# Two token tiles per statistics instruction, head sums inside a product, final rows summed on TensorE, an early gelu table load

## The chip, the core and the metric

The kernel runs on one core of one Trainium2 chip. TensorE (PE) multiplies, VectorE (DVE) and ScalarE (ACT) work on its results in PSUM and on SBUF, GpSimd (POOL) works on SBUF and issues the indirect transfers, SyncE (SP) issues the others. The engines run their own instruction streams in order and meet at semaphores. The metric is the device time of one execution in microseconds; lower is better.

## The reference

2048 tokens of 128 features pass through two residual blocks. Each block takes the normalised tokens and adds the normalised result. Cut to what matters (B = 4 sequences of 512, H = 8 heads, 8 experts, the two best per token):

```python
# block 1, on the normalised x
a = tanh(einsum('ble,hde->blhd', emb, Wa_w) + Wa_b)
bg = einsum('ble,hde->blhd', emb, Wb_w) + Wb_b
hs = scan(lambda h, ab: ab[0] * h + ab[1])            # along the sequence
Dx = emb @ D_w.T + D_b
out = _ln((einsum('blhd,hkd->blhk', hs, C_w) + C_b) * Dx, hn_g, hn_b)   # per head and token
sum_heads = (Dx + einsum('h,blhd->bld', head_w, out)) / nH
z = sum_heads @ Wout_w.T + Wout_b
u = z + _ln(z, norm_g, norm_b)
h_out = u + (gelu(u @ ffn1_w.T + ffn1_b) @ ffn2_w.T + ffn2_b)
attn = h_out @ proj_w.T + proj_b
# block 2, on the normalised x + _layernorm(attn)
shared = new_gelu(xf @ Wfc_s + bfc_s) @ Wproj_s + bproj_s
gate = normalised softmax weights of the two best of the 8 experts
routed = sum over e of (new_gelu(xf @ Wfc[e] + bfc[e]) @ Wproj[e] + bproj[e]) * gate[:, e:e+1]
x = x + _layernorm(shared + routed)
```

## The kernel before

The tokens go through in four chunks `c`, one sequence each, as four tiles `t` of 128 tokens (T = 4, P = 128, L = 512). One list of steps, ORDER, is written out by hand or by a planner; every engine walks through the whole list and runs its own part of each step. Thus the list alone sets each engine's order, and semaphores do the rest.

A chunk's first block goes: `x_stats` and `x_norm` (statistics and normalising), `x_turn` (transposes), then for each head `h` `gate_a` and `gate_b` (three products each, ACT adds the biases and the tanh, DVE scans in `gate_b`), `out` (product with C, DVE multiplies with dx), `turn` (PE transposes the head's result into PSUM, DVE takes statistics of each token tile). `h_var` makes the variance of heads 0 to 5 and then of 6 and 7 (PARTS), POOL raises it to -0.5; `h_pack` packs rstd and mean for a transpose, `h_turn`; `scale` multiplies each head and sums the heads: POOL adds some into `acc`, DVE adds those listed in OWN into the first of them and at the end adds that to `acc`. `z` is the product with Wout and its statistics, `u`, `u_turn`, `ffn_up` (gelu on ACT), `ffn_down`, `proj`, `attention` (statistics, residual) follow. Then comes the second block: `x1_norm`, `x1_turn`, `route`, `rank`, `place`, the shared expert `sh_up` and `sh_down`, and `deal`, in which POOL scatters the token rows to expert lists in DRAM. `slots` makes tables of 39 blocks of 128 rows; `b_load`, `b_turn`, `b_up`, `b_down`, `b_out` process the blocks `s`; blocks 17 to 38 can start only after chunk 3 has been dealt, and alternate between two sets of PSUM banks.

At the end `fin_add`, `fin_sum` and `fin_out`: SP loads the two expert rows of each token (`z_both`, which lies in o_t), POOL adds the shared expert's rows `sh` for chunks 0 and 1, DVE adds the parts into `f_t`, takes statistics, POOL makes rstd, ACT (chunks 0 to 2) or DVE (chunk 3) normalises, DVE adds the residual and SP stores.

`stats` is the helper for all other statistics: four `bn_stats` of 128 elements, each of which leaves count, mean and sum of squared deviations for the even and for the odd elements, and four `bn_aggr` that join the two halves into mean and variance. `rstd` on POOL takes such a variance, adds EPS and raises to -0.5.

## Time and profile before

| what | us |
|---|---|
| median of 3 runs | 359.72 (359.4 to 363.74) |
| profiled execution, its own time | 356.65 |
| its span, first to last instruction | 354.8 |
| PE busy / DVE busy / POOL busy / ACT busy | 275.0 / 237.1 / 193.5 / 184.4 |

Busy times are the union of an engine's instructions in the profiled execution. The profiled time holds 1.85 us outside the span. The rows further down show parts of this one execution.

### The profile page before, as it was taken

The numbers are of one execution on the slowest core, as the hardware profiler recorded it, in microseconds if no ns is written. First come the engines' busy times: TensorE is split into PE (matmuls) and PEld (weight loads), VectorE is DVE, ScalarE is ACT, GpSimd is POOL, SyncE is SP. The second block draws the span as 40 slices with busy tenths as digits, with TensorE's granted clock in tenths as the row PEclk, the third lists the DMA queues.
The fourth block names the chain that finished last, engine by engine and source line by source line (L and its number), as shares of the span: only waits on it lengthen the run. The fifth ranks groups of instructions, "written<-read, shape, count | busy, mean of one in ns | idle before, by whom it ended". The sixth has DMA issues, their size and how long they took to land.

```text
span 354.8 us, 5944 instructions
## 1 busy us (share of the span) xinstructions
PE 275.0 (77%) x1544; PEld 205.4 (58%) x1544; DVE 237.1 (67%) x813; ACT 184.4 (52%) x416; POOL 193.5 (55%) x226
## 2 busy tenths in 40 slices
...
GB/s 209 217 331 407 391 198 1 1 2 1 0 2 30 31 0 2 0 0 2 111 107 78 44 45 32 16 52 179 92 90 53 189 185 202 162 218 36 237 47 72
DMA packets 23219, 36.11 MB, mean 102 GB/s; under 512 B 3614, under 2 KB 13186, under 8 KB 23058
## 3 DMA queue, kind: packets, MB, share of 16 engines
q1 hardware_dynamic: 20914, 31.49, 28.2%
...
## 4 chain that ended last, share of the span: by engine, by line
PE 33%; DVE 28%; POOL 13%; issue 10%; DMA 7%; ACT 6%; SPq 1%; DVEq 0%; ACTq 0%; POOLq 0%
DVE o_t L1045 6%; PE ps L847 6%; PE ps L867 4%; DVE o_t L1118 4%; PE ps L812 3%; POOL rs_h L561 3%; PE ps L685 3%; PE ps L756 3%; PE ps L647 3%; DVE st_h L1129 2%; DMA xs<-x_rows 2%; POOL x_rows L608 2%; DVE o_t L1051 2%; PE ps L641 2%; DVE tok L1051 2%
## 5 line engine op out<-in xcount | busy, mean ns | idle before, releaser
L617 POOL DMA_INDIRECT y_rows<-b_y,xs x39 | 38.9, 998 | 32.2 <-ACT b_y L1019 27.8
L1011 ACT ACTIVATE b_g<-ps,par 128x128 f32<-128x128 f32 x156 | 44.4, 369 | 15.9 <-PE ps L847 15.8
L1118 DVE TENSOR_TENSOR_SCAN o_t<-a_t,b_t 128x512 f32<-128x512 f32 x32 | 41.8, 1312 | 6.9 <-ACT b_t L948 6.9
L867 PE MATMUL ps<-e_dn,b_g 128*128 x312 | 42.1, 278 | 1.9 <-ACT b_g L1011 0.7
L847 PE MATMUL ps<-bx,w_raw 128*128 128x128 f32 x312 | 42.6, 280 | 0.7 <-ACT b_g L1011 0.6
L1045 DVE TENSOR_TENSOR b_yb<-ps,bdn 128x128 f32<-128x128 f32 x39 | 11.3, 290 | 47.3 <-PE ps L867 47.0
L867 PEld LDWEIGHTS ps<-e_dn,b_g 128*128 128x128 f32 x312 | 38.4, 191 | 3.9 <-issue 3.5
L685 PE MATMUL ps<-o_t,w_nat 128*128 128x512 f32 x64 | 34.7, 624 | 7.4 <-DVE o_t L1051 7.2
L847 PEld LDWEIGHTS ps<-bx,w_raw 128*128 128x128 f32 x312 | 38.9, 194 | 2.5 <-issue 1.7
L641 PE MATMUL ps<-xT_hi,w_hi 128*128 128x512 f32 x72 | 35.7, 496 | 4.8 <-DVE xT_lo L1045 1.6
L944 ACT ACTIVATE a_t<-ps,par 128x512 f32<-128x512 f32 x32 | 22.0, 687 | 33.4 <-PE ps L643 29.4
L561 POOL TENSOR_TENSOR rs_h<-ve_h,mhalf 128x24 f32<-128x24 f32 (+1 forms) x8 | 25.0, 3126 | 24.2 <-DVE ve_h L1051 24.1
L608 POOL DMA_INDIRECT x_rows<-xrow,place_u x24 | 25.2, 1050 | 18.5 <-issue 11.8
L1129 DVE BATCH_NORM_STATS2 st_h<-ps 128x6 f32<-128x128 f32 x128 | 28.2, 282 | 9.2 <-PE ps L647 9.2
L571 POOL TENSOR_TENSOR acc<-acc,o_t 128x512 f32<-128x512 f32 x19 | 26.8, 1411 | 10.9 <-DVE o_t L1045 9.5
L948 ACT ACTIVATE b_t<-ps,par 128x512 f32<-128x512 f32 x32 | 22.1, 689 | 19.9 <-PE ps L643 19.7
L642 PE MATMUL ps<-xT_hi,w_lo 128*128 128x512 f32 x72 | 29.5, 410 | 0.0
L643 PE MATMUL ps<-xT_lo,w_hi 128*128 128x512 f32 x72 | 29.4, 408 | 0.0
L1019 ACT ACTIVATE b_y<-b_yb,xs 128x128 f32<-128x128 f32 x39 | 15.6, 402 | 17.9 <-DMA y_rows<-b_y,xs 9.0
L1051 DVE SCALAR_TENSOR_TENSOR o_t<-ps,par,dx 128x512 f32<-128x512 f32 x32 | 23.5, 735 | 1.1 <-PE ps L685 1.0
L647 PEld LDWEIGHTS ps<-con,o_t 128*128 128x128 f32 x132 | 16.0, 140 | 11.3 <-issue 6.4
L641 PEld LDWEIGHTS ps<-xT_hi,w_hi 128*128 128x128 f32 x72 | 14.1, 196 | 14.5 <-issue 3.7
...
## 6 DMA issues: line engine op xcount, KB each, us to landing
...
```

Of the source, the lines that this page charges most:

```text
L561: nc.gpsimd.tensor_tensor(out=rs_h[:, half], in0=ve_h[:, half], in1=mhalf[:, half], op=ALU.pow).then_inc(rstd_h, 1)
L608: nc.gpsimd.indirect_dma_start(out=x_rows, out_offset=bass.IndirectOffsetOnAxis(ap=place_u[:, beside(c), k, t:t + 1], axis=0), in_=xrows[b ...
L617: nc.gpsimd.indirect_dma_start(out=y_rows, out_offset=bass.IndirectOffsetOnAxis(ap=xs[:, s % XS, E:E + 1].bitcast(u32), axis=0), in_=b_y[: ...
L641: nc.tensor.matmul(dst, w_hi[:, w, :], x_hi, start=True, stop=False)
L685: nc.tensor.matmul(pc[:, :], w_nat[:, NATIVE_AT["c", h, 0], :], o_t[:, c % 2, h, :], start=True, stop=True).then_inc(c_mm, 1)
L847: ins = nc.tensor.matmul(u_bank(s)[:, tile(j)], w_up[:, s % US, tile(j)], bx[:, s % 2, :], start=True, stop=True)
L867: ins = nc.tensor.matmul(dst, b_g[:, s % 2, tile(j)], e_dn[:, bass.ds(e * F + j, 1), :], start=(j == 0), stop=(j == F - 1))
L1011: nc.scalar.activation(b_g[:, s % 2, tile(j)], u_bank(s)[:, tile(j)], ACT.Gelu_apprx_tanh, bias=par[:, bass.ds(e * F + (FC_B + F + j), 1)] ...
L1045: return nc.vector.tensor_tensor(out=dst, in0=a, in1=b, op=op)
L1051: return nc.vector.scalar_tensor_tensor(out=dst, in0=a, scalar=s, in1=b, op0=op0, op1=op1)
L1118: nc.vector.tensor_tensor_scan(out=o_t[:, c % 2, h, :], data0=a_t[:, h % 2, :], data1=b_t[:, h % 2, :], initial=0.0, op0=ALU.mult, op1=ALU ...
L1129: ins = nc.vector.bn_stats(out=st_h[:, h0 * T + t * (h1 - h0) + h - h0, :], in_=pt[:, tile(t)])
```

## The change

Four things, and a new ORDER. The steps are the same, apart from their places in the list.

Statistics: one `bn_stats` now reads two neighbouring tiles, element by element in turns (`"p (z e) -> p e z"`), so its even half is one tile and its odd half the other. Two instructions do what four did, all `bn_aggr` are gone, and mean and sum of squares stand in columns 1 and 2 of three. `rstd` divides by P itself. In `h_var` DVE has nothing left to do: POOL waits for the statistics of the heads and scales before its power. `h_pack` writes two copies with one instruction, twice.

Heads: `scale` no longer adds DVE's sum to `acc`; `z` multiplies both with Wout into the same PSUM bank, DVE's sum first. The scan that overwrites DVE's sum two chunks later waits for that product.

Final rows: PE sums `sh` and the two expert rows with products by the identity into four banks (`fins`). Between them stand STIR = 12 products of `bias_row` into a bank that nobody reads. Statistics and normalising read those banks; `f_t`, `res`, `mv_o`, `rs_o` and `nm_o` have a place for each chunk.

Gelu: at the end of `u_turn` ACT runs a gelu on one column into `early`, which nobody reads.

```diff
+STIR = 12
...
-    x_stats:0 x_norm:0 bias_sum weights:0 weights:1 weights:2 x_turn:0 dx:0 selectors weights:3 weights:4 gate_a:0:0
...
+    x_stats:0 x_norm:0 weights:0 weights:1 weights:2 x_turn:0 dx:0 weights:3 selectors gate_a:0:0 gate_b:0:0
...
-        st_i = sb("st_i", [P, T, 6])
-        mv_i = sb("mv_i", [P, T, 2])
...
+        mv_i = sb("mv_i", [P, T, 3])
...
+        mv_o = sb("mv_o", [P, B, T, 3])
+        nm_o = sb("nm_o", [P, B, T])
+        rs_o = sb("rs_o", [P, B, T])
...
-        f_t = acc
-        res = a_t
+        f_t, res = o_t[:, 1, 0:B, :], o_t[:, 1, B:2 * B, :]
...
+        fins = [pa, pb, pu, pv]
...
-                shifted = nc.gpsimd.tensor_scalar(out=rs, in0=mv[:, :, 1], scalar1=EPS, scalar2=None, op0=ALU.add)
+                shifted = nc.gpsimd.tensor_scalar(out=rs, in0=mv[:, :, 2], scalar1=1.0 / P, scalar2=EPS, op0=ALU.mult,
+                                                  op1=ALU.add)
...
-                pool.wait_ge(var_h, c * HH + k + 1)
+                pool.wait_ge(o_bn, c * H + PARTS[k][1])
+                link(nc.gpsimd.tensor_scalar(out=ve_h[:, half], in0=st_h[:, half, 2], scalar1=1.0 / P, scalar2=EPS,
+                                             op0=ALU.mult, op1=ALU.add))
                 nc.gpsimd.tensor_tensor(out=rs_h[:, half], in0=ve_h[:, half], in1=mhalf[:, half],
...
-            def fin_add(c):
-                if c < 2:
-                    pool.wait_ge(z_in[c], 16)
-                    pool.wait_ge(sh_sb, c + 1)
-                    nc.gpsimd.tensor_tensor(out=z_both[:, c, 1, :], in0=z_both[:, c, 1, :],
-                                            in1=sh[:, c, :, :].rearrange("p t e -> p (t e)"),
-                                            op=ALU.add).then_inc(z_sum, 1)
...
                 pe.wait_ge(whole, c + 1)
+                for t in range(T):
+                    nc.tensor.matmul(bank(c, 0)[:, tile(t)], o_t[:, c % 2, OWN[c][0], tile(t)],
+                                     w_nat[:, NATIVE_AT["wout", 0, 0], :], start=False, stop=False)
+                pe.wait_ge(summed, adds(c))
                 for t in range(T):
                     last = nc.tensor.matmul(bank(c, 0)[:, tile(t)], acc[:, c % 2, tile(t)],
                                             w_nat[:, NATIVE_AT["wout", 0, 0], :], start=False, stop=(t == T - 1))
...
+            def fin_add(c):
+
+                if c == 0:
+                    pe.wait_ge(sh_sb, B)
+                    for k in range(B):
+                        nc.tensor.matmul(fins[k][:, :], ident(), sh[:, k, :, :].rearrange("p t e -> p (t e)"),
+                                         start=True, stop=False)
+                    for k in range(STIR):
+                        bias_row(p_s, 0, True)
+                pe.wait_ge(z_in[c], 16)
+                nc.tensor.matmul(fins[c][:, :], ident(), z_both[:, c, 0, :], start=False, stop=False)
+                nc.tensor.matmul(fins[c][:, :], ident(), z_both[:, c, 1, :], start=False, stop=True).then_inc(z_sum, 1)
+
...
+                nc.scalar.activation(early[:, :], con[:, C_ID:C_ID + 1], ACT.Gelu)
...
-                    shifted(lambda t: f_t[:, c % 2, tile(t)], lambda t: f_t[:, c % 2, tile(t)], rs_b[:, c % 2],
-                            nm_b[:, c % 2]).then_inc(fin_n, 1)
+                    shifted(lambda t: f_t[:, c, tile(t)], lambda t: fins[c][:, tile(t)], rs_o[:, c],
+                            nm_o[:, c]).then_inc(fin_n, 1)
...
-            def stats(src, st, mv, ready):
-                for t in range(T):
-                    ins = nc.vector.bn_stats(out=st[:, t, :], in_=src(t))
-                link(ins)
-                for t in range(T):
-                    ins = nc.vector.bn_aggr(out=mv[:, t, :], in_=st[:, t, :])
+            def stats(src, mv, ready):
+
+
+                for k in range(0, T, 2):
+                    ins = nc.vector.bn_stats(out=mv[:, k:k + 2, :].rearrange("p z s -> p (z s)"),
+                                             in_=src(k).rearrange("p (z e) -> p e z", z=2))
                 ins.then_inc(ready, 1)
 
...
+            def two(k):
+                return slice(k * P, (k + 2) * P)
...
+                if c > 1 and h == OWN[c - 2][0]:
+                    dve.wait_ge(z_mm, c - 1)
...
-                for t in range(T):
-                    ins = nc.vector.bn_stats(out=st_h[:, h0 * T + t * (h1 - h0) + h - h0, :], in_=pt[:, tile(t)])
+                st = st_h[:, h0 * T:h1 * T, :].rearrange("p (t h) s -> p t h s", t=T)
+                for k in range(0, T, 2):
+                    ins = nc.vector.bn_stats(out=st[:, k:k + 2, h - h0, :],
+                                             in_=pt[:, two(k)].rearrange("p (z e) -> p e z", z=2))
                 ins.then_inc(o_bn, 1)
...
-            def h_var(c, k):
-                h0, h1 = PARTS[k]
-                half = slice(h0 * T, h1 * T)
-                dve.wait_ge(o_bn, c * H + h1)
-                me, m2e, mo, m2o = (st_h[:, half, n] for n in (1, 2, 4, 5))
-                v_tt(df_h[:, half], me, mo, ALU.subtract)
-                v_tt(sm_h[:, half], me, mo, ALU.add)
-                link(v_tt(m2_h[:, half], m2e, m2o, ALU.add))
-                link(v_tt(df_h[:, half], df_h[:, half], df_h[:, half], ALU.mult))
-                link(v_ts(df_h[:, half], df_h[:, half], 0.25, EPS, ALU.mult, ALU.add))
-                v_stt(ve_h[:, half], m2_h[:, half], 1.0 / P, df_h[:, half], ALU.mult, ALU.add).then_inc(var_h, 1)
...
-                nc.vector.tensor_copy(part(0).bitcast(f32r), r)
-                nc.vector.tensor_copy(part(2).bitcast(f32r), r)
-                link(v_stt(q_h[:, half], sm_h[:, half], -0.5, rs_h[:, half], ALU.mult, ALU.mult))
+                def parts(n):
+
+                    return rq[:, :, n * H:(n + 4) * H].rearrange("p t (a x) -> p t a x", a=2)[:, :, :, h0:h1]
+
+                nc.vector.tensor_copy(parts(0).bitcast(f32r), r.unsqueeze(2).to_broadcast([P, T, 2, h1 - h0]))
+                link(v_stt(q_h[:, half], st_h[:, half, 1], -1.0, rs_h[:, half], ALU.mult, ALU.mult))
                 v_tt(part(1), r, part(0), ALU.subtract)
-                nc.vector.tensor_copy(part(5).bitcast(f32r), q)
-                link(nc.vector.tensor_copy(part(3).bitcast(f32r), q))
+                link(nc.vector.tensor_copy(parts(3).bitcast(f32r), q.unsqueeze(2).to_broadcast([P, T, 2, h1 - h0])))
                 v_tt(part(4), q, part(3), ALU.subtract).then_inc(rq_sb, 1)
...
-                    link(v_tt(heads_[:, own, :], heads_[:, own, :], heads_[:, h, :], ALU.add))
-                if h == H - 1:
-                    dve.wait_ge(summed, adds(c))
-                    v_tt(acc[:, c % 2, :], acc[:, c % 2, :], heads_[:, own, :], ALU.add).then_inc(whole, 1)
+                    ins = v_tt(heads_[:, own, :], heads_[:, own, :], heads_[:, h, :], ALU.add)
+                    if h == OWN[c][-1]:
+                        ins.then_inc(whole, 1)
+                    else:
+                        link(ins)
...
-                total = f_t[:, c % 2, :]
-                wait(dve, fin_sb, c - 1)
-                if c < 2:
-                    dve.wait_ge(z_sum, c + 1)
-                    link(v_tt(total, z_both[:, c, 0, :], z_both[:, c, 1, :], ALU.add))
-                else:
-                    dve.wait_ge(z_in[c], 16)
-                    dve.wait_ge(sh_sb, c + 1)
-                    link(v_tt(total, z_both[:, c, 0, :], z_both[:, c, 1, :], ALU.add))
-                    link(v_tt(total, total, sh[:, c, :, :].rearrange("p t e -> p (t e)"), ALU.add))
-                stats(lambda t: total[:, tile(t)], st_b, mv_b[:, c % 2], var_o)
+                dve.wait_ge(z_sum, c + 1)
+                stats(lambda t: fins[c][:, two(t)], mv_o[:, c], var_o)
...
-                    link(normalise(lambda t: f_t[:, c % 2, tile(t)], lambda t: f_t[:, c % 2, tile(t)], mv_b[:, c % 2],
-                                   rs_b[:, c % 2]))
-                if c >= 2:
-                    dve.wait_ge(stored[c - 2], 16)
-                v_tt(res[:, c % 2, :], f_t[:, c % 2, :], x_all[:, c, :, :].rearrange("p t e -> p (t e)"),
+                    link(normalise(lambda t: f_t[:, c, tile(t)], lambda t: fins[c][:, tile(t)], mv_o[:, c], rs_o[:, c]))
+                v_tt(res[:, c, :], f_t[:, c, :], x_all[:, c, :, :].rearrange("p t e -> p (t e)"),
                      ALU.add).then_inc(fin_sb, 1)
```

The first place is DVE around `h_var` of chunk 0, at the last `turn` steps of that chunk. Before:

```order
L1051 SCALAR_TENSOR_TENSOR o_t<-ps,par,dx 128x512
L1129 BN_STATS st_h<-ps 128x6 x4
L1045 TENSOR_TENSOR df_h<-st_h 128x24
L1045 TENSOR_TENSOR sm_h<-st_h 128x24
L1045 TENSOR_TENSOR m_h<-st_h 128x24
L1045 TENSOR_TENSOR df_h<-df_h 128x24
L1048 TENSOR_SCALAR df_h<-df_h 128x24
L1051 SCALAR_TENSOR_TENSOR ve_h<-m_h,df_h 128x24
L1051 SCALAR_TENSOR_TENSOR o_t<-ps,par,dx 128x512
L1129 BN_STATS st_h<-ps 128x6 x8
```

And now, from the subtraction of the second `x_turn` on:

```order
L1059 TENSOR_TENSOR xT_lo<-ps,xT_hi 128x512
L1065 SCALAR_TENSOR_TENSOR o_t<-ps,par,dx 128x512
L1149 BN_STATS st_h<-ps 128x2x3 x2
L1065 SCALAR_TENSOR_TENSOR o_t<-ps,par,dx 128x512
L1149 BN_STATS st_h<-ps 128x2x3 x2
L1137 SCALAR_TENSOR_TENSOR o_t<-a_t,b_t 128x512
L1149 BN_STATS st_h<-ps 128x2x3 x2
L1137 SCALAR_TENSOR_TENSOR o_t<-a_t,b_t 128x512
L1065 SCALAR_TENSOR_TENSOR o_t<-ps,par,dx 128x512
```

The six small instructions are gone, a statistics row counts two instead of four (written 128x2x3, two tiles by three values), and scans (L1137) stand between the last of them.

The second place is ACT between `u_turn` (uT_hi, h_res) and the gelus f_g of chunk 0. Before:

```order
L884 ACTIVATE uT_hi<-ps 128x512
L959 ACTIVATE h_res<-ps,par 128x512
L948 ACTIVATE b_t<-ps,par 128x512
L944 ACTIVATE a_t<-ps,par 128x512
L948 ACTIVATE b_t<-ps,par 128x512
L967 ACT_TABLE_LOAD
L967 ACTIVATE f_g<-ps,par 128x512 x4
```

And now:

```order
L897 ACTIVATE uT_hi<-ps 128x512
L972 ACTIVATE h_res<-ps,par 128x512
L974 ACT_TABLE_LOAD
L974 ACTIVATE early<-con 128x1
L961 ACTIVATE b_t<-ps,par 128x512
L981 ACTIVATE f_g<-ps,par 128x512 x4
L957 ACTIVATE a_t<-ps,par 128x512
```

The table load moved from behind two gates' instructions to behind h_res, the one-column gelu goes with it, and a single b_t (an identity) stands between it and the gelus.

The third place is the end of PE's queue, with numbers of buffers. Before, it ends in the last expert block (e_dn are its weights):

```order
L867 MATMUL ps2<-e_dn,b_g 128x128
L867 ISA
L867 MATMUL ps2<-e_dn,b_g 128x128
L867 ISA
L867 MATMUL ps2<-e_dn,b_g 128x128
L140 UNCONDITIONAL_BRANCH
```

And now:

```order
L878 MATMUL ps4<-sh,con 128x512
L878 MATMUL ps5<-sh,con 128x512
L716 MATMUL ps6<-r3,one3 128x512 x12
L883 MATMUL ps0<-o_t,con 128x512
L884 MATMUL ps0<-o_t,con 128x512
L883 MATMUL ps1<-o_t,con 128x512
L884 MATMUL ps1<-o_t,con 128x512
L883 MATMUL ps4<-o_t,con 128x512
L884 MATMUL ps4<-o_t,con 128x512
L883 MATMUL ps5<-o_t,con 128x512
L884 MATMUL ps5<-o_t,con 128x512
L142 UNCONDITIONAL_BRANCH
```

Four products of sh, the filler into ps6 and two products per chunk follow the last block, where nothing stood.

## Rows read from the trace of the kernel before

**Rows 1.** Page, part 1 (busy us, share, instructions) and part 4 (chain by engine).
```profile
PE 275.0 (77%) x1544; PEld 205.4 (58%) x1544; DVE 237.1 (67%) x813; ACT 184.4 (52%) x416; POOL 193.5 (55%) x226
...
PE 33%; DVE 28%; POOL 13%; issue 10%; DMA 7%; ACT 6%; SPq 1%; DVEq 0%; ACTq 0%; POOLq 0%
```

**Rows 2.** Windows: from:to, length, busy us (count) of each engine, clock, DMA share, GB/s.
```profile
28.00:282.00 254.00, 214.32 (x1115) 151.39 (x1113) 196.00 (x678) 131.70 (x274) 138.05 (x142) 0.99 0.22 72
...
325.00:355.00 30.00, 0.48 (x4) 0.29 (x3) 13.05 (x47) 5.61 (x14) 13.15 (x19) 0.56 0.30 106
```

**Rows 3.** Lines by form, DVE: names, shapes, count | busy us, mean ns | idle before.
```profile
L1129 DVE BATCH_NORM_STATS2 st_h<-ps 128x6 f32<-128x128 f32 x128 | 28.2, 282 | 9.2 <-PE ps L647 9.2
...
L1045 DVE TENSOR_TENSOR acc<-acc,o_t 128x512 f32<-128x512 f32 x4 | 3.7, 927 | 0.1
...
L1045 DVE TENSOR_TENSOR df_h<-st_h 128x24 f32<-128x24 f32 x4 | 0.8, 198 | 0.1
...
L1045 DVE TENSOR_TENSOR df_h<-df_h 128x24 f32<-128x24 f32 x4 | 0.7, 183 | 0.1
...
L1045 DVE TENSOR_TENSOR df_h<-st_h 128x8 f32<-128x8 f32 x4 | 0.7, 167 | 0.1
...
L1045 DVE TENSOR_TENSOR df_h<-df_h 128x8 f32<-128x8 f32 x4 | 0.7, 166 | 0.1
```

**Rows 4.** Timeline of DVE near 40 us: start us, us, engine, line, instruction.
```profile
39.72 0.87 DVE L1129 BATCH_NORM_STATS2 st_h<-ps 128x6 f32<-128x128 f32 x4
...
40.62 0.20 DVE L1045 TENSOR_TENSOR df_h<-st_h 128x24 f32<-128x24 f32 x1
...
41.62 0.75 DVE L1051 SCALAR_TENSOR_TENSOR o_t<-ps,par,dx 128x512 f32<-128x512 f32 x1
```

**Rows 5.** Timeline of ACT at the gelus of chunk 0.
```profile
74.54 1.28 ACT L967 ACT_TABLE_LOAD   x1
...
75.84 1.27 ACT L967 ACTIVATE f_g<-ps,par 128x512 f32<-128x512 f32 x2
```

**Rows 6.** Waits of PE: who was waited for, us in total, times, longest us.
```profile
PE ps L641 <- ACT f_g L967: 3.2, 3, 1.4
...
PE ps L641 <- ACT o_t L967: 1.3, 1, 1.3
```

**Rows 7.** Chain of waits: start us, us, what (pieces of PE).
```profile
130.61 1.10 PE ps L732 x8
...
143.96 3.44 PE ps L756 x8
```

**Rows 8.** Lines by form, POOL: the first step of an rstd.
```profile
L496 POOL TENSOR_SCALAR rs_b<-mv_b 128x4 f32<-128x4 f32 x8 | 3.3, 411 | 10.3 <-DVE mv_b L1086 10.2
```

**Rows 9.** Timeline of ACT at the start, with what it waited for in brackets.
```profile
27.93 1.65 ACT L895 ACTIVATE xn<-x_all,nm_i,rs_i 128x128 f32<-128x128 f32 x4 [1.16 <-POOL nm_i L507]
```

**Rows 10.** Timeline of the end; last, the tile o_t loaded from y_rows.
```profile
333.10 3.10 POOL L626 TENSOR_TENSOR o_t<-o_t,sh 128x512 f32<-128x512 f32 x2 [4.80 <-DMA o_t<-y_rows]
...
336.02 0.38 DVE L1086 BATCH_NORM_AGGREGATE mv_b<-st_b 128x2 f32<-128x6 f32 x4
...
338.46 0.20 POOL L507 TENSOR_TENSOR nm_b<-nm_b,rs_b 128x4 f32<-128x4 f32 x1
...
338.69 1.65 ACT L895 ACTIVATE acc<-acc,nm_b,rs_b 128x128 f32<-128x128 f32 x4 [12.33 <-POOL nm_b L507]
...
349.41 1.11 DVE L1048 TENSOR_SCALAR acc<-acc,mv_b,rs_b 128x128 f32<-128x128 f32 x4
...
350.55 0.69 DVE L1045 TENSOR_TENSOR a_t<-acc,x_all 128x512 f32<-128x512 f32 x1
...
DMA to landing us min/median/max: 3.5/4.8/6.0
```

**Rows 11.** Windows after PE's last product (clock is the third number from the end).
```profile
327.00:328.00 1.00, 0.00 (x0) 0.00 (x0) 0.00 (x0) 0.00 (x0) 0.69 (x2) 1.00 0.02 1
...
328.00:329.00 1.00, 0.00 (x0) 0.00 (x0) 0.00 (x0) 0.00 (x0) 0.29 (x1) 0.77 0.02 0
```

More of the change, by code:

```diff
@@ L90 @@
-    acc_start:1 gate_a:1:1 gate_b:1:1 gate_a:1:2 gate_b:1:2 h_turn:0 scale:0:0 out:1:0 scale:0:1 scale:0:2 out:1:1
-    scale:0:3 scale:0:4 scale:0:5 turn:1:0 gate_a:1:3 scale:0:6 out:1:2 weights:5 scale:0:7 gate_b:1:3 gate_a:1:4
-    weights:6 z:0 u:0 gate_b:1:4 out:1:3 gate_a:1:5 turn:1:1 gate_b:1:5 gate_a:1:6 u_turn:0 gate_b:1:6 out:1:4
-    turn:1:2 gate_a:1:7 gate_b:1:7 x_stats:2 ffn_up:0 x_norm:2 turn:1:3 x_stats:3 ffn_down:0 turn:1:4 x_turn:2
-    out:1:5 proj:0 out:1:6 turn:1:5 h_var:1:0 dx:2 out:1:7 turn:1:6 attention:0 gate_a:2:0 turn:1:7 gate_b:2:0
@@ L100 @@
-    gate_b:3:1 out:2:6 gate_a:3:2 turn:2:4 ffn_up:1 turn:2:5 h_var:2:0 ffn_down:1 out:2:7 proj:1 h_pack:2:0
-    gate_a:3:3 turn:2:6 out:3:0 gate_b:3:2 attention:1 out:3:1 turn:2:7 h_var:2:1 gate_a:3:4 gate_b:3:3 gate_b:3:4
-    out:3:2 x1_norm:1 x1_turn:1 h_pack:2:1 gate_a:3:5 route:1 x2_split:1 h_turn:2 out:3:3 rank:1 deal:1 sh_up:1:0
-    place:1 turn:3:0 out:3:4 sh_up:1:1 turn:3:1 sh_up:1:2 sh_up:1:3 slots:0 turn:3:2 b_load:0 gate_b:3:5 sh_down:1
-    turn:3:3 scale:2:0 out:3:5 scale:2:1 scale:2:2 scale:2:3 scale:2:4 turn:3:4 gate_a:3:6 scale:2:5 b_turn:0
@@ L105 @@
-    b_load:1 scale:2:6 turn:3:5 b_turn:1 scale:2:7 b_up:0 gate_b:3:6 b_load:2 b_turn:2 b_up:1 b_load:3 b_load:4
-    acc_start:3 b_down:0 z:2 b_turn:3 u:2 out:3:6 b_load:5 gate_a:3:7 b_up:2 gate_b:3:7 u_turn:2 b_out:0 b_down:1
-    b_load:6 turn:3:6 h_var:3:0 out:3:7 ffn_up:2 turn:3:7 h_var:3:1 h_pack:3:0 b_turn:4 ffn_down:2 b_out:1
-    h_pack:3:1 b_load:7 b_up:3 proj:2 h_turn:3 b_load:8 b_down:2 scale:3:0 b_turn:5 scale:3:1 scale:3:2 attention:2
-    b_up:4 b_down:3 scale:3:3 scale:3:4 b_turn:6 scale:3:5 x1_norm:2 b_up:5 scale:3:6 b_down:4 x1_turn:2 b_out:2
@@ new lines @@
+    gate_b:1:4 weights:6 out:1:3 turn:1:0 z:0 u:0 out:1:4 gate_a:1:5 gate_b:1:5 turn:1:1 gate_a:1:6 u_turn:0
+    gate_b:1:6 out:1:5 turn:1:2 x_stats:2 ffn_up:0 gate_a:1:7 turn:1:3 gate_b:1:7 x_norm:2 x_stats:3 ffn_down:0
+    turn:1:4 x_turn:2 proj:0 out:1:6 turn:1:5 h_var:1:0 dx:2 out:1:7 attention:0 gate_a:2:0 turn:1:6 gate_b:2:0
+    gate_a:2:1 gate_b:2:1 turn:1:7 gate_a:2:2 gate_b:2:2 x1_norm:0 out:2:0 h_pack:1:0 h_var:1:1 gate_a:2:3
+    h_pack:1:1 x1_turn:0 out:2:1 route:0 x2_split:0 gate_a:2:4 out:2:2 h_turn:1 rank:0 sh_up:0:0 place:0 gate_b:2:3
@@ new lines @@
+    sh_up:0:1 turn:2:0 deal:0 sh_up:0:2 sh_up:0:3 gate_b:2:4 turn:2:1 acc_start:2 sh_down:0 turn:2:2 scale:1:0
+    out:2:3 scale:1:1 x_norm:3 scale:1:2 turn:2:3 scale:1:3 scale:1:4 out:2:4 gate_a:2:5 scale:1:5 scale:1:6
+    scale:1:7 gate_b:2:5 gate_a:2:6 gate_b:2:6 z:1 u:1 out:2:5 gate_a:2:7 turn:2:4 gate_b:2:7 u_turn:1 x_turn:3
+    turn:2:5 h_var:2:0 out:2:6 ffn_up:1 dx:3 ffn_down:1 gate_a:3:0 h_pack:2:0 proj:1 gate_b:3:0 gate_a:3:1 turn:2:6
+    out:2:7 attention:1 gate_b:3:1 gate_a:3:2 gate_b:3:2 turn:2:7 h_var:2:1 gate_a:3:3 x1_norm:1 out:3:0 gate_b:3:3
```

111 lines of the change are left out of this document (56 added, 55 removed).

## Prediction

> **What bounds the kernel now.** I read the page first: VectorE (DVE) is busy 237.1 us of 354.8, TensorE (PE) 275.0, and the chain that ended last goes 33% through PE, 28% through DVE and 13% through POOL [rows 1]. 28% of 354.8 is 99 us, so 0.42 of DVE's busy time lies on the chain; that share converts DVE time into end time below. The windows then split the span [rows 2]: from 28 to 282 us, where four chunks pass through attention, PE is busy 214 and DVE 196 of 254 us, both near their limit; from 325.0 to the end PE does 0.48 us of work and 30 us are a chain from engine to engine. From 282 to 325 PE runs the expert blocks back to back, which the change leaves alone. So three places matter: DVE's instructions in the chunks, ScalarE's (ACT) table load before the gelu, and the end.
>
> **The sum** is made against the profiled execution: 356.65 us, which is the span of 354.8 and 1.85 around it. The median of the runs, 359.72, lies 3.07 above; I take the changes in us from the profile and subtract them from the median.
>
> **Statistics of two tiles per instruction.** Today a group of four instructions of 128 elements takes 0.87 us [rows 4], one alone 0.282 [rows 3], so they start (0.87-0.28)/3, about 0.20 us, apart. The new instruction has 256 elements and reads them in turns from two tiles, 512 bytes apart. The trace shows no such read, so its price is bounded from both sides. The near row for dense elements is the difference of df_h<-df_h with 24 and 8 elements: (183-166)/16 = 1.06 ns an element. For elements 24 bytes apart, df_h<-st_h gives (198-167)/16 = 1.94 ns [rows 3]. Both are in SBUF. Dense, a pair lasts 0.28+0.136 = 0.42 and starts 0.335 after the one before: a group takes 0.75, 0.12 to 0.13 less than now. At 1.94 it lasts 0.64 and starts 0.56 after: 1.20, 0.32 more. 48 groups lie ahead of 282 us: 32 of the heads, 8 of z and proj read PSUM, 8 read x_all in SBUF. For the eight in SBUF I take 1.94, the row that fits: +2.6 us. For the forty in PSUM no row exists. I take the dense price there, since every PSUM instruction of DVE in these rows costs what its SBUF twin costs, and keep the other for a rival: -5.2.
>
> The strided rows speak against this part: 1.94 ns an element against 1.06 [rows 3]. The Trainium skill says, in Advanced Engine Details and Errata (SBUF Cachelines), that a stride which goes to another 16-byte line at each access loses speed; the trace agrees with these two numbers. The same page (PSUM Cachelines) wants every two consecutive elements in PSUM contiguous, which the new read never has; no run here shows that yet. By that rule the forty groups would cost +12.8 instead of -5.2, which is the first rival.
>
> **What goes from DVE beside it.** Sixteen groups of four aggregations ahead of 282 us, at 0.38 [rows 10]: -6.1. The six instructions of h_var, 40.62 to 41.62 for the part of six heads [rows 4], about 0.85 for that of two: 4 x 1.0 + 4 x 0.85 = -7.4. h_pack merges two pairs of copies, which start about 0.08 us apart, and makes them longer: -0.9. With the statistics, -2.6: -17.0 us of DVE, of which 0.42 on the chain: **-7.1**. In place of h_var's six, POOL takes one instruction ahead of its power, after the same o_bn wait. The nearest row is 0.41 us for 128x4 [rows 8]; with the wait behind it 0.5. Queued behind it on POOL are the sums of heads and the rstd steps. I convert it with the same share, 8 x 0.5 x 0.42 = **+1.7**.
>
> **Sum of heads in the product.** DVE loses four additions of 0.927 us [rows 3], -3.7, which stand between the last head and z, wholly on that path. PE gets a second set of four products per chunk: eight records took 1.10 us [rows 7], +4.4 on the same path, since the first set waits for DVE's own sum. Together **+0.7**. The new wait of a head's scan for z of two chunks before costs nothing: that product has ended a chunk earlier, and its buffer is the only thing it guards.
>
> **Gelu table.** The load takes 1.28 us and the first gelu starts 0.02 us behind it [rows 5]; PE waited 3.2 us for these gelus in three chunks [rows 6]. The load now stands behind h_res, where ACT waits for ffn_up's first product anyway, and no tanh stands between it and the gelus. I take **-3.2**, between 1.3 (the first chunk alone, where ACT came late) and 4.5 (with the 1.3 of the fourth chunk [rows 6]). If ACT were late there, the cover is gone and the load costs what it cost. The Trainium skill, ScalarE: Activation LUTs (What ACT_TABLE_LOAD costs), gives 2.66 us for a switch, half of it a drain; the row shows 1.28 and no gap behind, so the measurement decides; the page's figure would make this term about twice as large.
>
> **Start.** ACT stood 1.16 us before the normalising of chunk 1 [rows 9], behind POOL's table work. In the new order a gate_a comes first: **-1.2**, at most.
>
> **The end.** Now: y_rows lands at 333.10, POOL adds, and through sums, statistics, powers and normalising the last addition ends at 350.55+0.69 = 351.24 [rows 10]. After: PE adds the shared rows and does twelve filler products while it would idle from 325.5; four full products take 4 x 0.86 = 3.4 us [rows 7], a filler 0.43 at most, so it is ready at 334.1 at the latest. From 333.1 each chunk needs two products, 1.72; the four end at 334.9, 336.6, 338.4 and 340.1, behind the landings (the transfers took 3.5 to 6.0 us and the first ended at 333.10 [rows 10], so the last is there by about 337). Then DVE's queue binds: chunk 0 goes through statistics (0.75 us), POOL (336.40 to 338.66, 2.2) and ACT (1.65) [rows 10] to an addition at 339.8; the statistics of chunk 3 follow at 340.5; POOL and ACT serve the chunks in a row, some 1.9 us each (an estimate: POOL's 2.2 without the wait ahead of it), so chunk 2's addition ends at 344.2; chunk 3's normalising takes 1.1 [rows 10] and its addition 0.7: 346.0. **-5.2**.
>
> **The sum:** -7.1 +1.7 +0.7 -3.2 -1.2 -5.2 = -14.3, and 359.7 - 14.3 = 345.4 us. What the whole new order of steps gives or takes beyond these places has no row; I put it at zero and leave -3 to +3 for it in the range.
>
> **Rivals.** (1) *Strided PSUM reads cost what strided SBUF reads do.* For: the df_h rows. Against: they are SBUF. The statistics cost +15.4 instead of -2.6, DVE's -17.0 becomes +1.0, its term +0.4 instead of -7.1: 352.9. The Trainium skill's PSUM Cachelines rule, cited above, points here. (2) *The filler doesn't hold PE's clock.* In the trace the granted clock is 1.00 (2.4 GHz) until 328 and 0.77 in the next microsecond [rows 11]; from 325 to the end it is 0.56 on the mean, so nearly all of that stretch is at 1.2 GHz, PE's last product having ended at 325.5 [rows 2]. The filler has only three rows of the array at work. At 1.2 GHz the products take 3.4 us a chunk, the last ends at 346.8, statistics, power, normalising and addition bring 351: the end gains nothing and the time is 350.6. (3) *The relief of DVE turns into waits for PE*, which is busy 214 of 254 us: without the -7.1, 352.5. (4) *Slower:* the turned reads of PSUM cost DVE about 3 ns an element, because each element comes from the other tile. A group then takes 0.92+0.84 = 1.76 us, +0.88; 48 groups +42, less 14.4, make +28 for DVE, which with 196+28 of 254 becomes the bound; at 0.6 on the path +17, so +17 +1.7 +0.7 -3.2 -1.2 -5.2 = +9.8: 369.5. It decides from about 2.6 ns an element. Against it: no row of DVE is near that price.
>
> **Chances.** My forecast 0.47, (1) 0.25, (2) 0.12, (3) 0.06, (4) 0.10. The range: down to all of DVE's relief on the path, -17.0 for -7.1, the fourth gelu wait, -1.3, and -3 for the order, 331; up to (1) and (2) together, 352.9+5.2 = 358: 331 to 358, which leaves (4) and little else out. A measurement of this kernel can tell about 2% from no change, 7.2 us: faster is below 352.5. My forecast is there with 0.43, (1), which lies on the line, with 0.11, (2) 0.08, (3) 0.03: 0.65. Slower is (4) and a little of a bad order: 0.11. The same: 0.24.
>
> **What would show it.** A head's statistics group near 0.75 us for my forecast, 1.2 for (1), 1.7 for (4), and the x_all groups near 1.2; no aggregation; gelus that begin without a load ahead of them; a granted clock of 1.00 between 333 and 340; the last addition some 13 us behind the first landing of y_rows instead of 18; DVE busy about 210 us. The prediction is wrong where the statistics are slower than both rows, or where the new order leaves DVE idle.

## The result: 5% faster, and the profile after

The changed kernel takes 343.36 us (median of 4 runs, 341.08 to 345.6) against 360.71 (359.4 to 363.74): a ratio of 0.951, 95% interval 0.942 to 0.960. The forecast was 345.4. The profiled execution took 343.62, its span is 341.7. Executions more than 1.5% above the fastest of their kernel are left out of every ratio and mean here, among them four of the six of stats_alone (355.2 to 361.1 us, the profiled one too) and two of the six of order_before_gelu_late (352.6 and 352.8 us).

The page of the changed kernel: busy time of each engine, and the chain by engine [rows 1].

```profile
PE 294.1 (86%) x1612; PEld 217.9 (64%) x1612; DVE 205.5 (60%) x555; ACT 185.1 (54%) x420; POOL 190.6 (56%) x232
...
PE 38%; POOL 20%; DVE 17%; issue 8%; ACT 7%; DMA 7%; SPq 1%; ACTq 0%; POOLq 0%; DVEq 0%
```

DVE has 31.6 us less to do and falls from 28% of the chain to 17%, while POOL rises from 13% to 20%; PE has 19 us more (head sums, final rows, filler). DVE's groups, by line and form, that answer to [rows 3]:

```profile
L1149 DVE BATCH_NORM_STATS2 st_h<-ps 128x6 f32<-128x256 f32 x64 | 23.9, 415 | 3.9 <-PE ps L642 3.9
...
L1099 DVE BATCH_NORM_STATS2 mv_a<-ps 128x6 f32<-128x256 f32 x16 | 6.0, 419 | 4.7 <-PE ps L764 3.6 <-PE ps L731 1.1
...
L1099 DVE BATCH_NORM_STATS2 mv_b<-x_all 128x6 f32<-128x256 f32 x8 | 3.1, 426 | 0.1
...
L1099 DVE BATCH_NORM_STATS2 mv_i<-x_all 128x6 f32<-128x256 f32 x8 | 3.0, 416 | 3.5 <-DMA x_all<-emb 3.5
```

A pair takes 0.415 us from PSUM, as forecast (0.42), and the same from SBUF, where 0.64 was taken. DVE's timeline shows a group of a head, and one of x_all [rows 4]:

```profile
43.31 0.74 DVE L1149 BATCH_NORM_STATS2 st_h<-ps 128x6 f32<-128x256 f32 x2
...
72.75 0.76 DVE L1099 BATCH_NORM_STATS2 mv_i<-x_all 128x6 f32<-128x256 f32 x2
```

ACT ahead of the gelus of chunk 2 [rows 5]: the load stands behind h_res and the gelu needs none.

```profile
188.97 0.71 ACT L972 ACTIVATE h_res<-ps,par 128x512 f32<-128x512 f32 x1
189.70 1.28 ACT L974 ACT_TABLE_LOAD   x1
191.00 0.20 ACT L974 ACTIVATE early<-con 128x1 f32<-128x1 f32 x1
191.47 1.39 ACT L981 ACTIVATE f_g<-ps,par 128x512 f32<-128x512 f32 x2
```

The end on the timeline [rows 10], with the filler (the twelve products that nobody reads): the shared rows' products, the filler, the first products of y_rows with their wait for its landing, the first statistics and the last addition.

```profile
315.35 3.60 PE L878 MATMUL ps<-sh,con 128*128 128x512 f32 x8
318.87 3.01 PE L716 MATMUL ps<-r,one 3*128 3x512 f32 x12
323.34 0.94 PE L883 MATMUL ps<-o_t,con 128*128 128x512 f32 x1 [1.46 <-DMA o_t<-y_rows]
...
326.88 0.76 DVE L1099 BATCH_NORM_STATS2 mv_o<-ps 128x6 f32<-128x256 f32 x2 [10.93 <-PE ps L884]
...
337.80 0.69 DVE L1059 TENSOR_TENSOR o_t<-o_t,x_all 128x512 f32<-128x512 f32 x1
```

The experts' last product ends at 315.5, 10.0 us earlier than before; from there to the end of the last addition it is 23.0 us, where it was 25.7 (325.5 to 351.24). So 10 of the 13 us of span come from the chunks and 2.7 from the end. Windows of one microsecond there show why the end gave less than 5.2. Behind the length stand the busy times (and counts) of PE, of its weight loads, of DVE, ACT and POOL, then the granted clock, third from the end [rows 11].

```profile
322.00:323.00 1.00, 0.00 (x0) 0.00 (x0) 0.00 (x0) 0.00 (x0) 0.00 (x0) 1.00 0.98 401
323.00:324.00 1.00, 0.66 (x1) 0.30 (x2) 0.00 (x0) 0.00 (x0) 0.00 (x0) 0.83 1.01 414
324.00:325.00 1.00, 1.00 (x3) 0.40 (x2) 0.00 (x0) 0.00 (x0) 0.00 (x0) 0.50 1.05 430
...
327.00:328.00 1.00, 1.00 (x3) 0.38 (x2) 0.64 (x2) 0.00 (x0) 0.19 (x1) 0.96 0.00 0
```

The clock is 0.50 (1.2 GHz) from 324 to 327, while the first chunk is summed: its products take 3.5 us (323.34 to 326.84), a later chunk's 1.7.

**Time at full clock.** Each execution's record has its span and its mean granted clock. (1 - clock) x span, less the part that lies behind PE's last product in the profile (where no product is waited for; counted by whole microseconds), is the time that PE's clock lost; the execution without it is called its time at full clock below. What is taken off is an upper bound on what the clock cost, since a product that nobody waits for loses nothing. In the changed kernel the bound is close to the cost: its four executions, 341.1 to 345.6 us, come to 334.8 to 336.0. In the kernel before it is not: 37 executions within 6.5 us are still 5.7 us apart at full clock, and a microsecond of lost clock goes with about half a microsecond of time (the slope of time over lost clock in these executions is 0.5). So a difference of 1 to 2 us in that column may be nothing. The last column is the experts' last product in the profile.

| kernel | ratio to before (95%) | mean us | mean clock | at full clock | last product |
|---|---|---|---|---|---|
| before | 1 | 358.7 (37 runs) | 0.942 | 350.8 | 325.5 |
| changed | 0.951 (0.942 to 0.960) | 343.3 | 0.972 | 335.4 | 315.5 |
| order_before | 0.989 (0.986 to 0.993) | 353.5 | 0.955 | 341.2 | 323.0 |
| order_after | 1.026 (1.022 to 1.031) | 367.6 | 0.917 | 350.3 | 337.6 |
| stats_before | 1.001 (0.997 to 1.004) | 357.3 | 0.963 | 346.6 | 326.1 |
| stats_alone | 0.978 (0.971 to 0.985) | 350.8 | 0.946 | 344.2 | – |
| order_before_gelu_late | 0.976 (0.971 to 0.982) | 350.1 | 0.966 | 341.8 | 321.8 |
| gelu_late | 0.962 (0.955 to 0.968) | 345.6 | 0.969 | 337.3 | 316.1 |
| sum_before | 0.955 (0.949 to 0.961) | 343.8 | 0.965 | 333.6 | 316.3 |
| end_before | 0.961 (0.954 to 0.968) | 346.3 | 0.948 | 340.8 | 316.8 |
| stir_18 | 0.953 (0.949 to 0.956) | 340.9 | 0.977 | 335.5 | 313.4 |
| full_filler | 0.944 (0.937 to 0.951) | 339.7 | 0.978 | 335.2 | 313.3 |
| clock_and_tail | 0.953 (0.947 to 0.959) | 341.8 | 0.973 | 334.9 | 316.5 |

Each ratio is to the executions of the kernel before that ran beside it. Those beside the changed kernel took 361.1 us on the mean, the 37 beside the experiments 358.7 (the row of before); to these the changed kernel's ratio would be 0.957. So its 0.951 and another kernel's ratio are not told apart by 1% or less, and the mean times are given beside the ratios where it matters.

### The profile page after: what moved, and what is told of

It reads as the page before. It is cut to its first block, busy times and chain, and to the rows that moved or that the text cites. A ratio compares the mean times of both kernels' runs of the same rounds, so it can differ in the third digit from the quotient of the medians.

```text
span 341.7 us, 5826 instructions
## 1 busy us (share of the span) xinstructions
PE 294.1 (86%) x1612; PEld 217.9 (64%) x1612; DVE 205.5 (60%) x555; ACT 185.1 (54%) x420; POOL 190.6 (56%) x232
## 4 chain that ended last, share of the span: by engine, by line
PE 38%; POOL 20%; DVE 17%; issue 8%; ACT 7%; DMA 7%; SPq 1%; ACTq 0%; POOLq 0%; DVEq 0%
PE ps L846 8%; PE ps L866 6%; DVE o_t L1059 6%; POOL x_rows L611 4%; PE ps L755 3%; POOL rs_h L564 3%; PE ps L811 3%; PE ps L636 3%; DVE o_t L1137 2%; PE ps L642 2%; POOL hsel L550 2%; PE ps L637 2%; PE ps L638 2%; PE ps L680 2%; DMA xs<-x_rows 2%
## 5 line engine op out<-in xcount | busy, mean ns | idle before, releaser
L1137 DVE TENSOR_TENSOR_SCAN o_t<-a_t,b_t 128x512 f32<-128x512 f32 x32 | 39.4, 1238 | 14.7 <-ACT b_t L961 14.7
L636 PE MATMUL ps<-xT_hi,w_hi 128*128 128x512 f32 x72 | 39.0, 542 | 5.5 <-DVE xT_lo L1059 2.8
L611 POOL DMA_INDIRECT x_rows<-xrow,place_u x24 | 25.7, 1072 | 19.1 <-issue 10.0
L961 ACT ACTIVATE b_t<-ps,par 128x512 f32<-128x512 f32 x32 | 21.9, 685 | 15.4 <-PE ps L638 15.1
L1149 DVE BATCH_NORM_STATS2 st_h<-ps 128x6 f32<-128x256 f32 x64 | 23.9, 415 | 3.9 <-PE ps L642 3.9
L1065 DVE SCALAR_TENSOR_TENSOR o_t<-ps,par,dx 128x512 f32<-128x512 f32 x32 | 23.6, 738 | 2.9 <-PE ps L680 2.7
L564 POOL TENSOR_TENSOR rs_h<-ve_h,mhalf 128x24 f32<-128x24 f32 (+1 forms) x8 | 23.3, 2916 | 0.7
```

What stands on the lines that cost most here:

```text
L564: nc.gpsimd.tensor_tensor(out=rs_h[:, half], in0=ve_h[:, half], in1=mhalf[:, half], op=ALU.pow).then_inc(rstd_h, 1)
L611: nc.gpsimd.indirect_dma_start(out=x_rows, out_offset=bass.IndirectOffsetOnAxis(ap=place_u[:, beside(c), k, t:t + 1], axis=0), in_=xrows[b ...
L636: nc.tensor.matmul(dst, w_hi[:, w, :], x_hi, start=True, stop=False)
L1137: nc.vector.tensor_tensor_scan(out=o_t[:, c % 2, h, :], data0=a_t[:, h % 2, :], data1=b_t[:, h % 2, :], initial=0.0, op0=ALU.mult, op1=ALU ...
```

## The experiments

**The edits without the new order, and the order without the edits.** In both kernels the final rows' steps follow what the final rows do.

```
 ORDER = steps_of("""            # order_before: the changed kernel
-    <the new chunks and expert blocks>
+    <those of the kernel before>
 ORDER = steps_of("""            # order_after: the kernel before
-    <the old chunks and expert blocks>
+    <those of the changed kernel>
```

> The changed kernel with the steps of the chunks and the expert blocks in the order of the kernel before; only the final rows keep the new order. Theory of the parts (the prediction's: the edits carry the gain, the order nothing): 340 to 347 us, as the changed kernel with its 343.4. Theory of the order (most of the gain comes from steps that stand elsewhere, since TensorE's waits for o_t of VectorE fell from 7.2 us to about 2.6): 350 or more, and these waits are back above 5 us.

> The kernel before with the new order of the chunks and the expert blocks, the final rows in the old order, and no other edit. Theory of the parts: 357 to 364 us, no change. Theory of the order: 350 to 354, and z's statistics of chunk 1 start near 122 us instead of 131.7.

Neither theory holds. The edits alone gain 1.1%, the order alone loses 2.6%, and both together gain 4.9% (4.3% against the 37 executions). At full clock the edits alone gain 9.6 us of the 15.4 and the order alone nothing (350.3 against 350.8). The clock that order_after lost beyond the kernel before is thus enough for its 9 us; that it is their cause is argued, as no run holds the clock there. PE's timeline in order_after has a wait of 1.77 us in chunk 0, and the windows (columns as above) show the clock from 52 to 61 at 0.50:

```profile
51.38 0.85 PE L647 MATMUL ps<-con,rq 128*128 128x128 f32 x4 [1.77 <-DVE rq L1045]
```

```profile
50.00:51.00 1.00, 0.00 (x0) 0.00 (x0) 0.52 (x6) 0.00 (x0) 0.41 (x1) 1.00 0.04 10
...
52.00:53.00 1.00, 0.31 (x3) 0.09 (x1) 1.00 (x2) 0.60 (x1) 0.00 (x0) 0.50 0.00 0
...
60.00:61.00 1.00, 1.00 (x3) 0.41 (x2) 1.00 (x1) 0.00 (x0) 0.90 (x1) 0.50 0.00 0
61.00:62.00 1.00, 1.00 (x4) 0.81 (x3) 0.96 (x2) 0.00 (x0) 0.00 (x0) 0.53 0.00 0
```

z's first statistics start at 70.06 there, against 64.61 before and 62.46 in the changed kernel. Ahead of the last product the clock lost 20.5 us in this profile and 3.4 in that of before, 17.1 more, and the last product comes 12.1 later.

In order_before PE goes on waiting where it waited. Its waits for o_t of L1065 (L1051 before), in order_before, the changed kernel and the kernel before (us, times, longest):

```profile
PE ps L680 <- DVE o_t L1065: 6.4, 7, 3.5
```

```profile
PE ps L680 <- DVE o_t L1065: 0.9, 2, 0.6
```

```profile
PE ps L685 <- DVE o_t L1051: 7.2, 7, 3.5
```

The longest is the same 3.5 us with the old order in both kernels: `scale:1:0` to `scale:1:6` and two scans stand on DVE ahead of `out:2:3`, whose result frees the bank for the product of `out:2:4`. The new order has `out:2:3` behind `scale:1:0` and `out:2:4` behind `scale:1:4`. What DVE no longer does there is not what PE waits for. The new order takes 5.5 us from these waits (6.4 to 0.9) and 5.8 at full clock from the time (341.2 to 335.4); other waits change as well (for xrow, ACT's normalised rows of the second block, from 3.9 to 5.2), so that the one makes the other is likely and not shown.

**The old statistics in the new order, and the new statistics alone in the kernel before.** The first puts the four instructions and the aggregation, h_var on DVE and the single copies back; the second has these edits and no other.

```
-                for k in range(0, T, 2):                   # stats_before
-                    ins = nc.vector.bn_stats(out=mv[:, k:k + 2, :]..., in_=src(k)...)
+                for t in range(T):
+                    ins = nc.vector.bn_stats(out=st[:, t, :], in_=src(t))
+                link(ins)
+                for t in range(T):
+                    ins = nc.vector.bn_aggr(out=mv[:, t, :], in_=st[:, t, :])
```

> The changed kernel with the statistics of the kernel before: four instructions and four aggregations for a group, six instructions for h_var on VectorE, none for it on GpSimd. Theory of the prediction (0.42 of VectorE's busy time lies on the path): the statistics' terms come back, 7.1 less 1.7 and about 1 at the end, so 348 to 351 us. Rival, all of VectorE's relief is on the path: 17 and more, 358 to 362. Rival, the order carries the gain and VectorE has room: 343 to 346.

> The kernel before with the new statistics alone (pairs, no aggregation, GpSimd's instruction in place of VectorE's six, merged copies), in the old order. By the prediction's terms 7.1 less 1.7 in the chunks and some 1.3 at the end are gained: 0.98 to 0.985 of the time before. Theory of the fixed order, after the changed kernel in the old order had only 0.989: the time that VectorE gets back is spent in waits at the same places of the row, 0.99 to 1.00, and TensorE's longest wait for o_t of VectorE stays near 3.5 us.

Alone they gain 2.2% by the ratio and 6.6 us at full clock, by two executions; all six lie between 341 and 346 there, against 350.8. The prediction's terms and the 1.3 us expected at the end make 6.7 (7.1 - 1.7 + 1.3). In the new order their absence costs 14.0 us of mean time, 11.2 at full clock, and the last product comes 10.6 us later. DVE then has 21.8 us more (227.3 against 205.5), half of it on the path; I read this as fewer places in the new order where DVE's work is hidden.

**The gelu's table load.** Both kernels lack the one-column gelu, in the new and in the old order.

```
-                nc.scalar.activation(early[:, :], con[:, C_ID:C_ID + 1], ACT.Gelu)
```

> The changed kernel without the one-column gelu after h_res. Theory of the prediction: the load stands ahead of each chunk's first gelu again and 3.2 us come back, 0.960 of the time of the kernel before (the changed kernel had 0.951). Rival: in the new order ScalarE waits for ffn_up's product long enough, and nothing is seen of it: 0.949 to 0.953, and TensorE's waits for f_g stay under 1 us.

> The changed kernel in the old order of chunks and expert blocks, without the one-column gelu. In the old order shared-expert steps stand between u_turn of chunk 3 and its ffn_up; with the early gelu ScalarE loaded tables three times there (229.70, 231.20 and 234.07 us) and TensorE waited 3.97 us for the gelus. Theory that the early load is thrown away there: the wait goes back to about 1.3 us, the waits of chunks 0 to 2 come back (3.2 us), proj's statistics of chunk 3 near 244 to 245 instead of 246.85, and the time is 0.98 to 0.99 against 0.989. Rival, the three loads cost nothing that ends last: 247 to 249, 0.995.

In the new order the changed kernel is ahead by 2.3 us of mean time and 1.9 at full clock; by the traces the load in its old place costs nothing in chunks 0 and 1 (z's statistics of chunk 1 at 121.10, with the early load 120.99) and 0.9 in chunks 2 and 3 each, and the last product comes 0.6 later. In the old order the early load makes the kernel slower: 0.989 with it, 0.976 without, the intervals apart. The size is uncertain, since the two profiled executions have the same span, 349.1 us. ACT in chunk 3 of order_before, and PE's product that waits for it:

```profile
229.70 1.28 ACT L974 ACT_TABLE_LOAD   x1
231.00 0.20 ACT L974 ACTIVATE early<-con 128x1 f32<-128x1 f32 x1
231.20 1.28 ACT L1006 ACT_TABLE_LOAD   x1
232.50 1.27 ACT L1006 ACTIVATE s_g<-ps,par 128x512 f32<-128x512 f32 x2
...
234.07 1.28 ACT L981 ACT_TABLE_LOAD   x1
```

```profile
236.11 0.79 PE L636 MATMUL ps<-xT_hi,w_hi 128*128 128x512 f32 x1 [3.97 <-ACT o_t L981]
```

`sh_up:2:1` and `sh_up:2:2` stand between `u_turn:3` and `ffn_up:3`, and their tanh throws the gelu table out. PE waits 3.97 us for the gelu, and right behind it the clock is 0.50; without the early load the wait is 1.53. The waits for f_g in chunks 0 to 2, 3.2 us, come back without it. At full clock the two are not told apart (341.2 with the early load, 341.8 without), and the mean clock is lower with it (0.955 against 0.966): the loss goes with the clock.

**The head sum on DVE, and the old final rows,** each in the changed kernel.

```
-                    nc.tensor.matmul(bank(c, 0)[:, tile(t)], o_t[:, c % 2, OWN[c][0], tile(t)], ...)   # sum_before
+                    v_tt(acc[:, c % 2, :], acc[:, c % 2, :], heads_[:, own, :], ALU.add).then_inc(whole, 1)
-                nc.tensor.matmul(fins[c][:, :], ident(), z_both[:, c, 0, :], ...)                      # end_before
+                    link(v_tt(total, z_both[:, c, 0, :], z_both[:, c, 1, :], ALU.add))
```

> The changed kernel with VectorE's own sum of heads added to the others' by VectorE again, and one set of four products in z. Theory of the prediction (a gain of 3.7 and a price of 4.4): 0.7 us faster than the changed kernel, 0.949 of the time before. Rival, the added products run while TensorE would wait for VectorE and the additions stay on the path: 2 to 4 us slower, 0.957 to 0.962.

> The changed kernel with the final rows as before: GpSimd adds the shared rows for two chunks, VectorE sums in SBUF, no product of TensorE, and the steps of the final rows in the old order. By the prediction's term 5.2 us come back: 0.965 of the time before. By the traces (last product of the experts to last addition 25.7 us before, 23.0 after) 2.7 come back: 0.958. In both the last addition comes some 18 us behind the first landing of y_rows.

The head sum cannot be told from nothing by the ratio (0.955 against 0.951); at full clock DVE's addition is 1.8 us faster, while in its trace z of chunk 0 and the last product come 0.8 later, and on the mean of the executions the clock lost 2.3 us more than in the changed kernel. The sign of this term stays open. The old end gives back 1.0%, 3.0 us of mean time: its last product to last addition took 26.0 us, 3.0 more than the new end's 23.0. At full clock it gives back 5.4 (340.8 against 335.4), near the 5.2 of the forecast.

**The filler.**

```
-STIR = 12
+STIR = 18                                          # stir_18
-                        bias_row(p_s, 0, True)     # full_filler, with STIR = 5
+                        nc.tensor.matmul(p_s[:, :], ident(), sh[:, k % B, :, :].rearrange("p t e -> p (t e)"),
+                                         start=True, stop=True)
```

> The changed kernel with 18 filler products instead of 12. Theory of the gap: in the changed kernel the filler ended at 321.9 us and y_rows landed at 323.3; after these 1.5 us without work the granted clock was 0.50 from 324 to 327. Six more products of 0.25 us fill the gap: the clock stays at 1.00, the first final statistics start about 3.5 us behind the first landing's products begin at most 1.8 instead, all of the end comes some 1.8 us earlier, and the time is 340 to 343. Rival, the kind of filler is at fault (three rows of the array only): the clock falls to 0.50 all the same, and the time is 343.4 or a little more.

> The changed kernel with five products of all 128 rows (identity by the shared rows, result unused) in place of the twelve of three rows. With 18 of three rows the granted clock fell to 0.50 from 321 on while the filler was still running. Theory of the kind of filler: with all rows at work the clock stays at 1.00 through the sums, a chunk takes 1.7 us from the first on, the end from last product of the experts to last addition shrinks from 23.0 to about 21.2, 0.946 of the time before. Rival, the clock falls whatever runs there: the clock is 0.50 for three us in the sums, 0.951.

With 18 products of three rows (316.81 to 321.44) the clock falls while the filler runs, ahead of the first product of y_rows at 321.37:

```profile
319.00:320.00 1.00, 1.00 (x6) 0.82 (x5) 0.00 (x0) 0.00 (x0) 0.00 (x0) 1.00 0.80 303
320.00:321.00 1.00, 1.00 (x6) 0.63 (x4) 0.00 (x0) 0.00 (x0) 0.00 (x0) 0.88 1.00 401
321.00:322.00 1.00, 1.00 (x3) 0.50 (x2) 0.00 (x0) 0.00 (x0) 0.00 (x0) 0.50 1.03 414
```

With five products of all 128 rows it stays at 1.00 through the sums:

```profile
320.00:321.00 1.00, 1.00 (x4) 0.21 (x2) 0.00 (x0) 0.00 (x0) 0.00 (x0) 1.00 0.99 401
321.00:322.00 1.00, 1.00 (x4) 0.52 (x4) 0.00 (x0) 0.00 (x0) 0.00 (x0) 1.00 0.99 361
```

The kind of filler decides, not the gap: my theory of the gap fell. The kinds differ in rows and in length (a product of three rows starts 0.25 us behind the one before, one of 128 rows leaves two records 0.43 us apart); no run tells which of the two matters. With the full filler last product to last addition is 21.2 us, as expected, 1.8 less than in the changed kernel, and the kernel has the lowest ratio of all, 0.944; its interval (to 0.951) touches the changed kernel's ratio, so the 1.8 us are shown by the trace, not by the times alone, and the rest of the 3.6 us between the mean times is not accounted for.

**Two normalisings exchanged** on top of the full filler: in the final rows `nm` is left out for chunk 2 instead of chunk 3.

```
-                rstd(rs_o[:, c, :], mv_o[:, c], nm_o[:, c, :] if c < B - 1 else None, var_o, c + 1, rstd_o)
+                rstd(rs_o[:, c, :], mv_o[:, c], nm_o[:, c, :] if c != 2 else None, var_o, c + 1, rstd_o)
```

> The changed kernel with five filler products of all 128 rows, and the last two chunks' normalising exchanged: VectorE normalises chunk 2 (GpSimd then has no mean of it to scale), ScalarE chunk 3. GpSimd takes 2.25 us a chunk in the final rows of the changed kernel and 1.3 for the one that VectorE normalises. Theory that GpSimd's row of steps ends last: chunk 3's power starts 1.0 earlier, its normalising no longer stands behind VectorE's addition of chunk 2, about 0.5 to 0.8 us less than with the full filler alone (last product to last addition 21.2, then 20.5), 0.942. Rival, VectorE's normalising of 1.36 us ends last in the middle instead: 21.2 or more, 0.944 to 0.947.

The end took 20.5 us (316.5 to 337.05), 0.7 less, as the theory said. The time does not show it: this profile was already 1.5 us later at z of chunk 0 (64.29 against 62.76), behind a low clock from 58 to 62, before anything that differs had run. PE had waited 1.3 us for o_t there (to 58.66); in the profile with the full filler alone the same wait (to 58.57) left the clock at 1.00.

**Prices of reads.** Seven unused instructions added to the changed kernel.

```
+                    for k, src in enumerate((every[:, 0:2 * P], fours[:, :, 0], every[:, 0:P])):
+                        nc.vector.bn_stats(out=pr[:, k, :], in_=src)
+                    v_tt(pq[:, 0, 0:80], sixes[:, :, 1], sixes[:, :, 4], ALU.subtract)     # 24 bytes apart
+                    v_tt(pq[:, 1, 0:80], every[:, 0:80], every[:, 2 * P:2 * P + 80], ALU.subtract)
```

> The changed kernel with extra VectorE instructions whose results are not used: behind the first statistics, in SBUF, bn_stats over 256 dense elements, over 128 elements 16 bytes apart and over 128 dense ones, and subtractions of 80 and of 24 elements, 24 bytes apart and dense; ahead of the first head's statistics, in PSUM, bn_stats over 256 dense, 128 dense and 128 elements 16 bytes apart. Theory that the order of the addresses costs nothing for one-operand reads: each strided one lasts as long as its dense twin within 20 ns, 256 dense about 415 ns. Theory of the prediction's SBUF price (1.94 ns an element against 1.06): 128 strided about 0.1 us more than 128 dense, the 80 strided 70 ns more than the 80 dense. The time itself says nothing, since VectorE has more to do.

The groups of the added tiles (ns least/median/most): SBUF, then PSUM with 256 dense, 128 dense, 128 elements 16 bytes apart; last the subtractions.

```profile
L1128 DVE BATCH_NORM_STATS2 pr<-x_all x3: 275/365/411, 4.3 to 4.9; 128x6 f32<-128x128 f32 x2, 128x6 f32<-128x256 f32 x1
L1160 DVE BATCH_NORM_STATS2 pr<-ps x1: 411/411/411, 25.3 to 25.3; 128x6 f32<-128x256 f32 x1
L1161 DVE BATCH_NORM_STATS2 pr<-ps x1: 285/285/285, 25.6 to 25.6; 128x6 f32<-128x128 f32 x1
L1162 DVE BATCH_NORM_STATS2 pr<-ps x1: 286/286/286, 25.8 to 25.8; 128x6 f32<-128x128 f32 x1
...
L1061 DVE TENSOR_TENSOR pq<-x_all x4: 174/212/278, 5.1 to 5.6; 128x80 f32<-128x80 f32 x2, 128x24 f32<-128x24 f32 x2
```

In SBUF 128 elements 16 bytes apart cost 365 ns, dense 275: 0.70 ns an element more; 80 elements 24 bytes apart cost 278, dense 234 (the two have a mean of 256), 0.55 more. In PSUM the stride costs nothing (286 against 285). Turns between two tiles cost nothing in either. So both theories were half right: a stride in SBUF has a price, the alternating read has none.

## Why the prediction was right, and where it was not

- **Statistics of two tiles: right, with two terms mis-sized.** The PSUM groups took 0.74 to 0.76 us (0.75 forecast). The reason given, that a PSUM instruction costs what its SBUF twin costs, has no twin in the rows shown, but the trace of before has one: 282 ns from PSUM (st_h), 281 from x_all (st_b). The eight groups in SBUF were put at +2.6 by the 24-byte rows; they too took 0.76, 0.11 less than four of before, -0.9. POOL's eight instructions were put at 0.5 us each and took 2.4 in all (1.5 + 0.9). Rivals (1) and (4) needed a price for PSUM that no read here paid. The Trainium skill's Vector Engine (DVE) Microarchitecture Reference (5.2 Measured stream behaviour on trn2) reports the full read rate for a one-source read that takes its elements in turns from two regions and writes one word for two read. 412 ns in turns against 411 dense agrees. The loss of a stride by 16-byte lines, cited in the prediction, shows in the strided read (365 against 275) and not in the read in turns. Of the rule for PSUM cited there (Advanced Engine Details and Errata, PSUM Cachelines) no cost is seen in these reads: 286 against 285, and the measurement decides.
- **0.42 of DVE on the path: near in the old order.** The statistics alone gained 6.6 us at full clock, 6.7 by the terms, but from two executions, which are 1.3 us apart there, and DVE lost 20.7 us (237.1 to 216.4) where the terms count 17.0 ahead of the end. In the new order the share is about 0.5 (10.6 of 21.8).
- **Table load, -3.2: wrong.** "No tanh stands between it and the gelus" holds only in the new order. There it is worth 0.6 (by the last product) to 2.3 us (by the mean times), since in chunks 0 and 1 a load ahead of the gelu delays nothing that follows; in the old order the early load costs 1.3% by the ratios.
- **New order, 0: the step that missed most.** With the edits it gives 10.2 us of mean time (353.5 to 343.3), 5.8 of them at full clock (341.2 to 335.4). Without them it gives nothing at full clock and loses 2.6%. The range left -3 to +3 for it, too little.
- **The end, -5.2: 3.0.** The sum took for granted that the filler holds the clock; rival (2), that it doesn't, happened, at 1.8 us instead of 5.2, because the clock came back in the second chunk's sums. The last addition came some 15 us behind the first landing of y_rows (13 forecast, 18 before). With a filler that holds the clock the end is worth 4.5 (25.7 to 21.2).
- **Start, -1.2:** ACT's wait ahead of xn went from 1.16 to 0.55, so 0.6 at most, and xn itself starts at 29.33 instead of 27.93; no run tests this term. **Head sum, +0.7:** open in sign, within 2 us.
- **The total** came out by luck: the order's gain, put at nothing, took the place of what the load and the end did not give.
